# The embedding's bias laid down by DMA, with accumulating gathers, in place of an addition on VectorE

### What does this kernel compute?

```python
h = (take(W.T, ids) + b) * sqrt(128)              # embedding; the change is here
h = h + layernorm(linear_attention(layernorm(h)))  # 8 heads, decays, causal
h = h + moe(layernorm(h))                          # top 2 of 32 experts, silu(g) * u, inner width 256
```

### What does the change do?

Two transfers on SyncE's queue copy the bias row into the places of units 4 to 15 of `h2` (24 sequences, 128 partitions, 512 bytes each: 1.57 MB). The gathers of these units accumulate onto what lies there (`compute_op=ALU.add`); GpSimd waits for both transfers before the gathers of unit 4. The gathers of units 12 to 15 move behind the scatters of units 0, 2, 4 and 6. VectorE adds the bias for units 0 to 3 only, and the statistics of the others wait for the gather itself. Each unit has its own semaphore, as before.

```diff
-GATHERS = 16
+GATHERS = UNITS
+PLAIN = 4
+AHEAD = 12
...
+            tok_b = rows[ROW_TOKB:ROW_TOKB + D].rearrange("(a b n) -> a b n", a=1, b=1)
+            for first, end in ((PLAIN, AHEAD), (AHEAD, UNITS)):
+                n = (end - first) * U
+                sp.dma_start(h2[:, first * U:end * U, :], tok_b.broadcast_to([P, n, D])).then_inc(bias_placed, 16)
...
             def gather(u):
 
-                if u >= GATHERS:
-                    pool.wait_ge(e_ready, u - GATHERS + 1)
+                if u in (PLAIN, AHEAD):
+                    pool.wait_ge(bias_placed, 16 * 2)
                 for s in range(U):
-                    pool.indirect_dma_start(h2[:, u * U + s, :], None, wt,
-                                            bass.IndirectOffsetOnAxis(ap=ids_sb[:, u * U + s:u * U + s + 1], axis=0))\
-                        .then_inc(emb_in[u % GATHERS], 16)
+                    where = bass.IndirectOffsetOnAxis(ap=ids_sb[:, u * U + s:u * U + s + 1], axis=0)
+                    if u < PLAIN:
+                        ins = pool.indirect_dma_start(h2[:, u * U + s, :], None, wt, where)
+                    else:
+                        ins = pool.indirect_dma_start(h2[:, u * U + s, :], None, wt, where, compute_op=ALU.add)
+                    ins.then_inc(emb_in[u], 16)
...
-            gather(4)
             assert n[0] == CONST_POOL
-            for u in range(5, UNITS):
+            for u in range(4, AHEAD):
                 gather(u)
...
                 scatter(u)
+                if u % 2 == 0 and AHEAD + u // 2 < UNITS:
+                    gather(AHEAD + u // 2)
...
             def stats1(u):
 
-                dve.wait_ge(e_ready, u + 1)
+                if u < PLAIN:
+                    dve.wait_ge(e_ready, u + 1)
+                else:
+                    dve.wait_ge(emb_in[u], 16 * U)
...
-                if on(0) and t > 0:
+                if 0 < t < PLAIN:
                     embedded(t)
```

More of the change, by code:

```diff
@@ L261, in build @@
         e_ready = sem("e_ready")
+        bias_placed = sem("bias_placed")
         st1_ready = sem("st1_ready")
```

### Where does the old version spend its time?

The page is one execution under the profiler, slowest core; times in us unless marked ns, Lnnn a source line. Parts: engine busy times, 40 slices in busy tenths (PEclk is TensorE's granted clock), DMA queues, the critical chain, the costliest instruction groups (busy, mean ns, idle before and its releaser), DMA issues.

```text
span 307.0 us, 9856 instructions
## 1 busy us (share of the span) xinstructions
PE 282.3 (92%) x2925; PEld 231.9 (76%) x2925; DVE 268.5 (87%) x946; ACT 216.6 (71%) x674; POOL 201.4 (66%) x230
## 2 busy tenths in 40 slices
PE   2779999999999999969879999999999999999873
PEld 2356776666666677635679999999999999999821
DVE  7688999999999999995779999988988888999771
ACT  2547888888888887543556887887888788788701
POOL 6877777555555556667747666766757877667640
PEclk9999999999999999997999999999999999999999
DMA  3576766566565311223763532223333233320797
GB/s 88 187 288 223 223 218 200 187 196 213 197 220 197 111 58 58 62 62 97 232 220 82 127 101 75 66 66 87 101 81 85 68 94 91 90 71 7 234 357 232
DMA packets 33924, 43.38 MB, mean 141 GB/s; under 512 B 6546, under 2 KB 27299, under 8 KB 31953
## 3 DMA queue, kind: packets, MB, share of 16 engines
q1 hardware_dynamic: 23552, 14.25, 17.4%
q10 hardware_dynamic: 4032, 15.73, 14.9%
q0 software_dynamic: 6288, 12.78, 13.0%
HBM read 27.87 MB, written 14.78 MB: 139 GB/s over the span
## 4 chain that ended last, share of the span: by engine, by line
PE 49%; DVE 26%; issue 10%; DMA 5%; SPq 4%; POOL 3%; ACT 1%; DVEq 1%; ACTq 0%; POOLq 0%
PE bank L1499 9%; PE sc_all L1479 9%; PE sc_all L1483 9%; DVE work L890 4%; DVE st L847 3%; POOL expert_rows L537 3%; DMA wgu_sb<-expert_rows 3%; SPq L419 2%; PE bank L1463 2%; PE sc_all L1265 2%; DVE work L861 2%; PE bank L1313 2%; PE sc_all L1519 2%; DVE aog L910 2%; PE sc_all L1246 2%
## 5 line engine op out<-in xcount | busy, mean ns | idle before, releaser
L537 POOL DMA_INDIRECT expert_rows<-work x95 | 96.8, 1019 | 43.9 <-issue 30.0
L496 POOL DMA_INDIRECT dispatched_rows<-rr,slot x64 | 63.9, 998 | 39.2 <-DVE slot L996 22.2
L1193 DVE SCALAR_TENSOR_TENSOR work<-sc_all,wcur,work 128x128 f32<-128x128 f32 x190 | 57.9, 346 | 14.8 <-PE sc_all L1483 9.6
L729 ACT ACTIVATE work<-sc_all,wcur 128x128 f32<-128x128 f32 x190 | 59.3, 363 | 3.7 <-PE sc_all L1479 1.6
L1499 PE MATMUL bank<-wd_sb,work 128*128 x380 | 58.6, 277 | 2.7 <-DVE work L1193 2.6
L1479 PE MATMUL sc_all<-work,wcur 128*128 128x128 f32 x380 | 58.1, 276 | 0.8 <-DVE wcur L1130 0.8
L1483 PE MATMUL sc_all<-work,wcur 128*128 128x128 f32 x380 | 58.0, 275 | 0.0
L736 ACT ACTIVATE work<-bank,work 128x128 f32<-128x128 f32 x95 | 34.9, 367 | 29.8 <-PE bank L1499 29.8
L1499 PEld LDWEIGHTS bank<-wd_sb,work 128*128 128x128 f32 x380 | 50.1, 192 | 3.9 <-issue 3.8
L1479 PEld LDWEIGHTS sc_all<-work,wcur 128*128 128x128 f32 x380 | 50.0, 192 | 1.1 <-ACT work L723 1.0
L1130 DVE COPY wcur<-wgu_sb 128x516 f32 x95 | 49.1, 517 | 1.2 <-issue 0.7
(11 more groups left out here) (208 smaller groups left out, 509.4 us busy)
## 6 DMA issues: line engine op xcount, KB each, us to landing
wgu_sb<-wgu ACTq DMA_DIRECT2D x8, 1032.0 KB
work<-dispatched_rows SPq DMA_DIRECT2D x95, 65.0 KB
wd_sb<-wd ACTq DMA_DIRECT2D x4, 1024.0 KB
wgu_sb<-expert_rows SPq DMA_DIRECT2D x16, 256.0 KB
rr<-rr SPq DMA_DIRECT2D x16, 128.0 KB, 2.9
bd_sb<-bd ACTq DMA_DIRECT2D x2, 1024.0 KB
expert_rows<-work POOLq DMA_INDIRECT x95, 2.3
out<-wgu_sb SPq DMA_DIRECT2D x5, 256.0 KB, 5.5
```

Of the source, the lines that this page charges most:

```text
L496: pool.indirect_dma_start(xs_dram, bass.IndirectOffsetOnAxis(ap=slot[:, u % BUFS, k, s:s + 1], axis=0), rr[:, u % BUFS, k, s, :], None).th ...
L537: pool.indirect_dma_start(y_dram, bass.IndirectOffsetOnAxis(ap=xs[:, r, D + 1:D + 2].bitcast(U32), axis=0), ysb[:, j % Y, :], None, bounds ...
L729: nc.scalar.activation(sg[:, r, q * P:(q + 1) * P], g_ps[r][:, q * P:(q + 1) * P], ACT.Silu, bias=wcur[:, j % WB, 2 * FF + q:2 * FF + q + ...
L1193: V.scalar_tensor_tensor(out=hh[:, r, q * P:(q + 1) * P], in0=u_ps[r][:, q * P:(q + 1) * P], scalar=wcur[:, j % WB, 2 * FF + 2 + q:2 * FF ...
```

### What were the times without the change?

| what | value |
|---|---|
| measured, median of three | 307.53 us |
| the profiled execution's own time | 308.75 us |
| its span in the trace | 307.0 us |
| TensorE busy in the span | 282.3 us (92%) |
| VectorE busy | 268.5 us (87%) |
| ScalarE busy | 216.6 us (71%) |
| GpSimd busy | 201.4 us (66%) |
| granted TensorE clock, mean | 0.993 |
| chain that ended last | TensorE 49%, VectorE 26% |
| the embedding's 32 gathers, GpSimd | 31.6 us busy, 987 ns each, 2.8 us to landing (median) |
| from 64 to 72 us: VectorE / TensorE busy | 7.96 / 7.79 of 8.00 us |
| VectorE's wait for a gather (unit 2, before its addition at 13.06 us) | 1.49 us |

### What was expected?

VectorE was taken to set the attention part's pace from about 40 to 107 us, TensorE the expert part's. From 307.5 us, 2.5 us came off for shorter steps and 0.2 us was added for a later start: 305.2 us (303.9 to 307.3).

### Did it help?

The kernel now needs 9.4% more time.

| | before | after |
|---|---|---|
| median | 307.12 us (4 runs, 306.7 to 308.03) | 336.51 us (4 runs, 335.12 to 336.65) |
| ratio | | 1.0942, 95% interval 1.091 to 1.0975 |
| span of the profiled execution | 307.0 us | 334.9 us |
| VectorE busy | 268.5 us | 266.0 us |
| packets of DMA in all | 33,924 | 39,715 |

What follows compares the result with a forecast made beforehand.

Steps and rivals of the forecast that it cites:

- The step that failed: At the start: bias transfers and moved gathers lie beside the chain of waits, costing only 0.2 us for a later start.
- a later start: First units' gathers share the DMA engines with the bias transfers; 0.2 us taken off the gain.
- The 20 us: Unit 4's gathers leave GpSimd at 14.66 us, read some 20 us later: room to wait for 1.5 MB of bias.
- The rival: Bias transfers hold up weights and first units' gathers by 3 to 4 us, above 1 us of slack; ends at 308.5 us.
- VectorE's share: Attention part, about 40 to 107 us: VectorE loses 0.34 us in nine steps, at most 3.1 us; 2.5 us counted.
- nine steps: Attention steps whose pace VectorE sets, 7.49 us each, between value matmuls at 39.48 and 106.86 us.
- The 0.28 us a step: Gain counted for each VectorE-paced attention step, as TensorE and VectorE also wait for each other; 2.5 us in all.
- the whole slack counted for TensorE: Between query and value matmuls in a VectorE-paced step: 0.80 us against 0.44 us never held up, so 0.36 us.
- GpSimd's share: Four gathers moved behind scatters were to fit in the 2.2 us for which GpSimd waits in a step.

### Why was the prediction wrong on the transfers and right on VectorE?

The prediction was 305.2 us (303.9 to 307.3), with a chance of 0.10 for slower by over 0.5%; measured were 336.51 us, 9.4% above before.

- **The main cause: 3,072 packets that read the same 512 bytes of DRAM.** The bias row is 512 bytes long and is laid 24 times in each of 128 partitions. Read from that one row, the two transfers landed 31.2 and 46.0 us after issue, one packet in 13.4 ns. Read from 3,072 distinct places, with the same queue, packet size and number, they landed in 8.1 and 9.7 us and the kernel took 305.58 us. Read from eight copies 576 bytes apart, a packet took 2.3 ns and the kernel 307.65 us (one execution). These two show that the repeated address is the cause; what they leave out is a single copy of the row in a tensor of its own, which was not run.
- **The step that failed** is that what is added lies beside the chain, with 0.2 us off for a later start. That term measured 31.75 us in the changed kernel. The prediction argued with the size (1.5 MB) and with some 20 us from the issue of unit 4's gathers to their reading, and gave the transfers no duration. It took the bytes as the price; the number of reads of one place was the price. The 20 us were misread as well: before, the gathers of unit 4 are issued at 14.66 us and its bias is added at 24.15 us, its statistics are taken at 29.40 us, so what the change leaves is 14.7 us.
- **Where the 31.75 us lie.** 25.2 us come from unit 0, which the change left alone: its plain gathers were issued at 3 to 6 us behind the bias, and VectorE's first addition began at 34.64 us instead of 9.45. The remaining 6.6 us come from GpSimd's wait for the bias (35.0 us, until 49.43) and the 8.82 us in which the accumulating gather behind it landed, so that unit 4 was read at 60.17 us, after 4.48 us of waiting by VectorE. TensorE, idle before that, then ran at its lower clock for a while: granted 0.57 from 60 to 64 us, a pair of query matmuls 0.85 us instead of 0.43 us. With the two transfers alone added to the kernel before, into a place that nobody reads, it took 333.48 us, 26.5 us more: the first part by itself.
- **The rival was named, but mis-sized.** The prediction's strongest way to the other side was that the transfers hold up the first gathers, by 3 to 4 us, ending at 308.5 us. For the gathers the mechanism is the one that came; the delay was 25.2 us at the first unit. A delay of 3 to 4 us is about what a quick transfer costs: with the bias read from distinct places the first addition came 0.8 us later (10.27 instead of 9.45 us) and the value matmuls that stand at 39.48 us before came 4.2 us later (43.64 us). Most of these 4.2 us arose while TensorE worked at half pace (a pair of query matmuls 0.85 instead of 0.43 us at 14 and 22 us), a cost that the prediction did not have. That this kernel took 305.58 us, close to the 305.2 us forecast, is therefore in part luck: in its trace a start 4.2 us later, not 0.2 us, is made good by 3.2 us from shorter steps, not 2.5 us, and by 2.5 us behind them, where before the granted clock was 0.87 from 135 to 140 us and 0.79 from 140 to 145 us, and here it was 1.00 from 130 to 150 us.
- **VectorE's share was right in its mechanism.** The forecast was that nine steps lose an addition of 0.34 us of VectorE each, that TensorE just follows (about 7.15 us a step), and that 2.5 us come of it. In the changed kernel a step takes 7.13 us instead of 7.49, 3.2 us in nine. With the transfers and the accumulation left out and the rest of the change kept, the kernel took 304.61 us, 2.4 us below before. The 0.28 us a step that was counted for engines that wait for each other was too careful; 0.36 us came. That is the whole slack counted for TensorE and slightly more than the 0.34 us removed; why it is more is open. TensorE sets the pace now: it holds 65% of the chain that ended last and VectorE 5%, against 49% and 26% before.
- **GpSimd's share was not costed.** An accumulating gather occupies it for 1.55 us against 0.94 us for a plain one. With distinct places for the bias, the gathers of units 4 to 11 still ran far enough ahead, since that kernel took 305.58 us and its steps 7.13 us. The gathers behind the scatters are eight, two for a unit; a pair occupies GpSimd for 3.5 us (53.80 to 57.32 us), more than the 2.2 us for which it waits in a step, and the steps show nothing of it. What separates this kernel from the 304.61 us without bias is, in the traces, the later start: the value matmuls that stand at 39.24 us without the bias stand at 43.64 us with it. The spans of the two traces are only 2.1 us apart, partly because from 130 to 140 us the granted clock was 0.83 without the bias and 1.00 with it. The medians are 1.0 us apart; the execution traced with distinct places was the slowest of five (307.25 us), and the others have no trace.
- The sum by measured terms: 31.75 (later start) - 3.2 (shorter steps) - 0.6 = 27.9 us, the difference of the two spans. The 0.6 us is the remainder for all that lies behind these steps, not a reading of its own.

### What carries over to other kernels?

Before a broadcast from DRAM is put beside a chain, count how many packets read the same short row: 3,072 of them took 46 us here. Cut the row's packets to fewer and longer ones, or read from a few copies: eight copies, or the row laid eight times in a row, were enough to bring 1.57 MB down to 7 to 10 us. And look at who shares the DMA engines in the first microseconds: a transfer that nobody waits for can hold up the first small gathers, on which everything waits, so it is worth trying to place it behind them (no run here did).

### What did the runs show of the hardware?

- Reads of one and the same 512 bytes of DRAM were done at one in 13.4 ns (38 GB/s), whether the 16 DMA engines were busy for 83.8% of the time (8 to 12 us) or for 11.7% (16 to 20 us). A low share of busy DMA engines did not mean that a transfer was nearly through. Reads of eight places, each 384 times, went at one in 2.3 ns. Few and long reads of one place did not queue like this: 384 packets of 4 KB from the same 4 KB (1.57 MB) landed within 9.2 us.
- The gathers of another queue stood still meanwhile. In the changed kernel, from 20 to 24 us, with the DMA engines busy for 12% of the time (queue, kind: packets, MB, share of 16 engines):

```profile
q1 hardware_dynamic: 308, 0.16, 12.0%
q0 software_dynamic: 2, 0.00, 0.3%
```

  Before, GpSimd's queue q0 had 83 packets done in the 4 us from 8 to 12 us alone; after, it had none from 8 to 20 us.
  The Trainium skill, "DMA: Bandwidth & Descriptors", section "Queues, rings and completion order", has each DMA engine take turns between its queues packet by packet. The trace shows no such turns: from 8 to 20 us no packet of q0 stands between those of q1, and a gather issued at 4.6 us landed only when the first bias transfer did, at about 34 us. What held it, with most engines idle, no run shows.
- After a late start TensorE worked at half pace for a while. With the bias read from distinct places a pair of query matmuls took 0.85 us at 14.07 and at 22.27 us, against 0.43 us at 13.06 us before; with the bias laid eight times in a row it took 0.85 us at 15.47 us, with a granted clock of 0.66 from 15 to 20 us. In both, the value matmuls of the fifth unit take 0.45 us, about as before (0.46 us).
- An accumulating gather of 128 rows takes GpSimd 1.55 us, a plain one 0.94 us. The 24 of them raised the packets of q0 from 6,288 to 8,976, by 112 a gather.
